# L1 attention and routed layers as one block, with two routed groups ahead of the last attend

## The chip, the cores and the metric

The kernel runs on one core of one Trainium2 chip. The metric is the device time of one execution in microseconds (us). Before the change the median of three runs is 5778.03 us, between 5777.06 and 5782.53 us.

## The reference, cut to what matters

A tower of five stages works in float32 on a state `h` of 128 samples x 128 tokens x 64 values. The change touches the seam between the second and the third stage and what they need at their start.

```python
h = tokenise(x)                                    # convolutions, pooling, self-attention
h = h + L1_attention(layernorm(h))                 # 64 pairs of samples, 8 heads, L1 distance
h = h + routed(layernorm(h), route_id, Wi, Wr, Ws, Wo)
h = h + causal_attention(layernorm(h))
h = h + experts(layernorm(h))

# L1 attention
a = softmax(-sum(|q - k|) / sqrt(d))               # d = 64, one zero logit is added
o = (a @ vf + a.T @ vb).sum(heads)
y = (o * sigmoid(1.702 * o)) @ fanin + b

# routed layers: each pair of samples has one of 16 routes
t = relu(x @ Wi.T + bi)
for l in range(2):
    t = relu(t @ (Ws[l] + Wr[l, route] + I).T + bs[l] + br[l, route])
out = t @ Wo.T + bo
```

## The kernel before

`build` keeps `h` in SBUF (partition = token) and all eight PSUM banks as `banks`, and calls five stages, one after the other. Each stage is a block: a hand-written order of instructions for each of the five engines (PE, DVE, ACT, POOL, SP), which meet at its end. Behind it `Part.end` opens a second block in which SP alone sets back every semaphore of the stage, one `sem_clear` each (line 62; 44 for L1 attention, 26 for the routed layers, 42 for the causal attention), and all engines meet again.

**L1 attention** (`l1_attention`, lines 634 to 1078). DVE first folds the weights: it makes guarded inverses of `wk_rows` (128x512) and `wk_cols` (lines 767 to 780), multiplies them into `wq` (784), sets some small tables; PE and DVE make `qsum`, and then PE makes the first q. POOL only sets four buffers to constants (754 to 757), for which DVE waits. The 64 pairs then run in a loop of 32 steps (`PERIOD`) each. In each step DVE and ACT make four tiles of |q - k| for four keys (932, 972) into `tiles`, a ring of four (`RING`), and PE sums them over the width into PSUM bank 0 or 1 (`quad`, 1002). Every eight steps a bank of 32 keys is done: DVE adds the terms (855), ACT takes the exponentials (949), DVE sums, inverts, normalises (873) and transposes (879). SP spills the result to DRAM and reads it back in two other orders, as `eT` (716) and, when the last bank of a pair is through, as `aS` (740). The table `VECTOR_AT`, `SCALAR_AT`, `TENSOR_AT` and `BANK_AT` gives the step at which each of these is placed; what lies beyond step 31 falls into the next pair's steps. Of the pair before (`prev`) PE makes v at step 1 (`make_v`, 1033, banks 4 to 7), attends at step 17 (`attend`, 1045 and 1049, bank 3), which waits for `aS`, `eT` and v, and fans in at step 25 (1056); ACT and DVE gate at 21 and 22, and DVE adds to `h` at 31 (889, 893). The last call of the steps, with `prev` = pair 63 and nothing else, is called the tail here: no tiles are made in it.

**Routed layers** (`routed_layers`, lines 1099 to 1278). SP loads the weights of the two stages that follow (1145). DVE adds the identity to the shared weights (1172), copies them as route 16 (1175), adds them to all 16 routes (1176, 128x4128) and works out the 64 route numbers (1179 to 1189). Then 16 groups of eight samples follow. For a group DVE does the layer norm (lines 80 to 89, then 94, with the root on POOL, 99), PE transposes it into bank 0 (1253), DVE copies it to `xT` (1198), PE multiplies with `wi` into banks 1 and 2 (1245), ACT applies the relu (1224), PE and ACT do two layers with the pair's own weights in banks 3 to 6 (1263, 1229), PE multiplies with `wo` into bank 7 (1273), and DVE adds the bias and adds the result to `h` (1206, 1209). POOL copies the weights of each pair's route to `own` (1162). The transposes of the next group stand between the two layers of this one, and the layer norm runs two groups ahead.

**Causal attention and experts** follow as blocks with the same kind of end.

Of the kernel before, what the change touches and what calls it, by code (L numbers as in the profile page):

```python
# [76 lines left out]

def layer_norm_start(dve, nc, n, src, b, s):
# [39 lines left out]
def tokenise(nc, A, h, PS, early, x_dram, half_dram):  # L118
# [515 lines left out]
def l1_attention(nc, A, h, PS, given, x_dram, half_dram):  # L634
# [8 lines left out]
    with ExitStack() as ctx:  # L643
# [59 lines left out]
        with nc.Block() as block:  # L703
            @block.sync
            def _(sp):
# [44 lines left out]
                pair(PAIRS - 1, 1, True)  # L750

            @block.gpsimd
            def _(pool):
# [3 lines left out]
                nc.gpsimd.memset(a[:], 1.0).then_inc(s.zeroed, 1)  # L757

            @block.vector
            def _(dve):  # L760
# [317 lines left out]
        p.end()  # L1078

def routed_weights(nc, ctx, A):

    p = Part(nc, ctx, "rtw")
    wi = p.sb("wi", [P, 2, HID])
    wr = p.sb("wr", [P, LAYERS, ROUTES + 1, HID + 1])
    ws = p.sb("ws", [P, LAYERS, HID + 1])
    wo = p.sb("wo", [P, D])
    bi = p.sb("bi", [P, 1])
    bo = p.sb("bo", [P, D])  # L1090
    ident = p.sb("ident", [P, P])
    ids = p.sb("ids", [1, PAIRS], I32)
    loads = [(wi[:], A.rt_wi), (wr[:, :, 0:ROUTES, :], A.rt_wr), (ws[:], A.rt_ws), (wo[:], A.rt_wo),
             (bi[:], A.rt_bi), (bo[:], A.rt_bo), (ident[:], A.ident), (ids[:], A.route_id)]
    return named(wi=wi, wr=wr, ws=ws, wo=wo, bi=bi, bo=bo, ident=ident, ids=ids, loads=loads,
                 loaded=p.sem("loaded"))


# [968 lines left out]
```

## Time and profile before

| | |
|---|---|
| median of 3 runs | 5778.03 us |
| profiled execution | 5776.87 us |
| its span | 5775.1 us |
| PE busy, share of the span | 5407.0 us, 94% |
| DVE busy | 5254.0 us, 91% |
| ACT busy | 5091.8 us, 88% |
| POOL busy | 161.4 us, 3% |
| mean granted TensorE clock | 0.982 |

The span runs from the first to the last instruction, and the time of the execution has 1.77 us around it. A busy share is the time in which an engine has an instruction at work. Times in rows are from the start of the span. A row of the timeline gives start, duration, engine, line, operation, output<-input with shapes, the number of instructions, and in brackets the idle time before them and who ended it. Buffer numbers are left out of names, and `l1` is shown as `l`.

### The profile page before, as it was taken

The numbers are of one execution on the slowest core, as the hardware profiler recorded it, in microseconds if no ns is written. First come the engines' busy times: TensorE is split into PE (matmuls) and PEld (weight loads), VectorE is DVE, ScalarE is ACT, GpSimd is POOL, SyncE is SP. The second block draws the span as 40 slices with busy tenths as digits, with TensorE's granted clock in tenths as the row PEclk, the third lists the DMA queues.
The fourth block names the chain that finished last, engine by engine and source line by source line (L and its number), as shares of the span: only waits on it lengthen the run. The fifth ranks groups of instructions, "written<-read, shape, count | busy, mean of one in ns | idle before, by whom it ended". The sixth has DMA issues, their size and how long they took to land. (4 is left out here: it accounts for less than half of the span.)

```text
span 5775.1 us, 133469 instructions
## 1 busy us (share of the span) xinstructions
PE 5407.0 (94%) x50178; PEld 2233.0 (39%) x50198; DVE 5254.0 (91%) x8814; ACT 5091.8 (88%) x7327; POOL 161.4 (3%) x162
## 2 busy tenths in 40 slices
PE   7969999999999999999999999999999679989878
PEld 3433333333333333333333333333333456666533
DVE  5869999999999999999999999999999669999877
ACT  2559999999999999999999999999999459999844
POOL 0100000000000000000000000000000210000020
PEclk9979999999999999999999999999999889999989
DMA  8912222222222222222222222222222100000000
GB/s 142 151 37 68 73 72 68 68 69 75 68 65 68 76 68 68 68 77 68 67 68 77 68 68 68 76 68 68 68 69 74 50 1 1 0 0 0 1 12 19
DMA packets 402341, 342.67 MB, mean 59 GB/s; under 512 B 64722, under 2 KB 373970, under 8 KB 383954
## 3 DMA queue, kind: packets, MB, share of 16 engines
q1 hardware_dynamic: 401746, 334.44, 23.0%
q8 instruction: 410, 6.72, 0.5%
q14 instruction: 185, 1.52, 0.1%
HBM read 181.14 MB, written 153.11 MB: 58 GB/s over the span
## 5 line engine op out<-in xcount | busy, mean ns | idle before, releaser
L972 ACT ACTIVATE l_tiles<-l_qs,l_nxh 128x1024 f32<-128x1024 f32 x3712 | 3897.3, 1138 | 112.8 <-PE banks L1002 90.0
L1002 PE MATMUL banks<-l_tiles,l_window 128*32 128x512 f32 x32768 | 3599.5, 594 | 55.7 <-DVE l_tiles L932 33.5
L932 DVE TENSOR_SCALAR l_tiles<-l_qs,l_xT 128x1024 f32<-128x1024 f32 x4480 | 3085.1, 745 | 79.3 <-PE banks L1002 78.6
L1002 PEld LDWEIGHTS banks<-l_tiles,l_window 128*32 128x32 f32 x32768 | 1022.0, 110 | 2488.1 <-issue 2184.4
L1458 ACT ACTIVATE ca_pr<-ca_sc,ca_nmax 128x128 f32<-128x128 f32 x1024 | 397.5, 398 | 4.7 <-DVE ca_nmax L1428 4.7
L855 DVE SCALAR_TENSOR_TENSOR banks<-banks,l_xterm,l_terms 128x128 f32<-128x128 f32 x768 | 222.7, 351 | 2.6 <-PE banks L1002 2.6
L873 DVE TENSOR_TENSOR l_a<-l_a,l_den 128x512 f32<-128x512 f32 x256 | 175.6, 686 | 44.6 <-issue 44.6
L1458 ACT ACTIVATION_READ_ACCUMULATOR ca_pr<-ca_sc,ca_nmax 128x1 f32 x1024 | 203.1, 198 | 0.0
L1523 PE MATMUL banks<-caw_ident,ca_pr 128*128 128x128 f32 x1024 | 139.9, 280 | 61.3 <-DVE ca_pr L1409 61.3
L879 DVE STREAM_TRANSPOSE l_aT<-l_a 128x512 f32<-128x512 f32 x256 | 180.3, 704 | 0.1
L862 DVE TENSOR_REDUCE l_den<-l_a 128x4 f32<-128x516 f32 x256 | 174.9, 683 | 4.1 <-ACT l_a L949 4.1
L1409 DVE SCALAR_TENSOR_TENSOR ca_pr<-ca_pr,caw_later,ca_tot 128x1024 f32<-128x1024 f32 x128 | 164.5, 1285 | 4.5
L949 ACT ACTIVATE l_a<-banks 128x512 f32<-128x512 f32 x256 | 148.6, 580 | 17.9 <-DVE banks L855 17.9
L1428 DVE TENSOR_REDUCE ca_nmax<-ca_sc 128x8 f32<-128x1024 f32 x128 | 156.2, 1220 | 4.4
L1425 DVE TENSOR_TENSOR ca_sc<-banks,caw_mask 128x1024 f32<-128x1024 f32 x128 | 156.0, 1219 | 3.4 <-PE banks L1515 2.4
L1571 PE MATMUL banks<-ca_prT,ca_v 128*64 128x128 f32 x2048 | 138.6, 277 | 20.8 <-ACT ca_prT L1481 20.7
L1538 PE MATMUL banks<-ca_xT,caw_wqk 64*128 64x256 f32 x1024 | 149.8, 412 | 7.7 <-DVE ca_k L1431 4.3
L846 DVE TENSOR_TENSOR l_v<-banks,l1w_bv 128x1024 f32<-128x1024 f32 x128 | 152.3, 1190 | 0.0
L1515 PEld LDWEIGHTS banks<-ca_k,ca_q 64*128 64x128 f32 x2048 | 130.9, 189 | 42.0 <-issue 41.6
L1515 PE MATMUL banks<-ca_k,ca_q 64*128 64x128 f32 x2048 | 143.3, 280 | 0.8 <-issue 0.8
L1523 PEld LDWEIGHTS banks<-caw_ident,ca_pr 128*128 128x128 f32 x1024 | 109.6, 141 | 84.3 <-DVE ca_pr L1409 80.7
L1045 PE MATMUL banks<-l_aS,l_v 128*64 128x128 f32 x2048 | 127.6, 278 | 15.0 <-DMA l_aS<-l_by_query 15.0
(269 smaller groups left out, 4263.8 us busy)
## 6 DMA issues: line engine op xcount, KB each, us to landing
l_bounce<-l_a SPq DMA_DIRECT2D x1024, 64.0 KB, 2.1
l_eT<-l_bounce SPq DMA_DIRECT2D x256, 256.0 KB, 3.2
l_by_query<-l_aT SPq DMA_DIRECT2D x1024, 64.0 KB, 2.4
l_aS<-l_by_query SPq DMA_DIRECT2D x64, 1024.0 KB, 4.8
tok_taps<-tok_bounce SPq DMA_DIRECT2D x96, 128.0 KB, 7.3
tok_xin<-in_x_rows_dram SPq DMA_DIRECT2D x64, 128.0 KB, 4.9
l_xT<-l_x SPq DMA_DIRECT2D x128, 64.0 KB, 4.0
tok_bounce<-tok_h SPq DMA_DIRECT2D x16, 257.0 KB, 3.6
```

The source lines that it names most:

```text
L855: nc.vector.scalar_tensor_tensor(out=logits, in0=logits, scalar=xterm[:, bank, c:c + 1], in1=terms[:, c // 2], op0=ALU.subtract, op1=ALU.add)\
L862: nc.vector.tensor_reduce(den[:, slot, :], a[:, slot, :, 0:T + 1], AX.X, ALU.add).then_inc(s.total, 1)
L873: nc.vector.tensor_tensor(e, e, spread(den[:, slot, :], 2, T), ALU.mult).then_inc(s.norm, 1)
L879: nc.vector.transpose(aT[:, slot].rearrange("p a (c k) -> p c a k", c=QUADS), a[:, slot, :, 0:T].rearrange("p c (a r) -> p c a r", r=32)). ...
L932: nc.vector.tensor_scalar(tiles[:, m, c, :], qs[:, j, :], xT[:, j, 0, key:key + 1], 0.0, ALU.subtract, ALU.max).then_inc(s.tile_vector, 1)
L972: nc.scalar.activation(tiles[:, m, c, :], qs[:, j, :], ACT.Abs, scale=0.5, bias=nxh[:, j, key:key + 1]).then_inc(s.tile_scalar, 1)
L1002: mm = nc.tensor.matmul(PS[32 * c:32 * c + 32, bank % 2, :], window[:, hh, BANK_QUADS - 1 - kq:BANK_QUADS - 1 - kq + 32], tiles[:, m, :, h ...
L1409: nc.vector.scalar_tensor_tensor(out=pr[:, e], in0=pr[:, e], scalar=later[:, 0:1], in1=spread(tot[:, e], 2, TOK), op0=ALU.mult, op1=ALU.mult)\
L1428: nc.vector.tensor_reduce(nmax[:, e], sc[:, e], AX.X, ALU.max, negate=True).then_inc(s.nmax, 1)
L1458: last = nc.scalar.activation(pr[:, e, c, :], sc[:, e, c, :], ACT.Exp, bias=nmax[:, e, c:c + 1], accum_out=tot[:, e, c:c + 1])
L1515: mm = nc.tensor.matmul(PS[:, 2 + a, hp * TOK:(hp + 1) * TOK], q[rows, kslot, hp, kb % 2, kb // 2, :], k[rows, kslot, hp, kb % 2, kb // 2, ...
L1523: mm = nc.tensor.transpose(PS[:, 4 + c // 4, (c % 4) * TOK:(c % 4 + 1) * TOK], pr[:, b % 2, c, :], ident[:])
```

## The change

1. **One block.** `routed_layers` no longer opens a block of its own. It returns functions, and `l1_and_routed` (the former `l1_attention`) calls them in its own block. There is one `Part.end` with the semaphores of both, 69 clears in all.
2. **Two groups ahead.** In the tail the routed groups 0 and 1 are placed: on PE `tensor_x(0)` at step 2 and the two `tensor_step` at steps 12 and 14, ahead of `attend` at 17; on DVE the layer norm of group 0 at steps 0 and 5, its `xT` at 8, the layer norm of group 1 at 10, and the two `vector_step` at 12 and 14; on ACT the two `scalar_step` at 12 and 14. Groups 2 to 15 follow behind the last pair's add (`rest`).
3. **Weights folded by POOL.** `shared_weights` runs on POOL, right behind its four memsets at the start of L1. The one addition over 128x4128 is now two over 128x2064.
4. **Banks.** The relu's first products use banks 0 and 1, the two layers banks 4 to 7, and both the transposes and the output use bank 2. So the transposes of a group wait until DVE has read the output of the group before the current one, and the output product waits until DVE has copied the next group's `xT`.
5. **Memory.** Buffers that aren't alive together share one tensor, `arena`, that is the ring `tiles` during L1: `tokenise`'s `xin`, `taps` and `xT`, the weights of the last two stages, and `hid`, `own` and `res` of the routed layers. So those weights are loaded by SP behind the last pair's `aS`, and POOL waits for the ring's last use before it fills `own`.

The diff, cut to its core (the bodies of the routed steps are the old ones but for the banks and the waits shown):

```diff
@@ routed_layers
+    def shared_weights(pool):
+        nc.gpsimd.memset(ln.minus_half[:], -0.5).then_inc(s.half_set, 1)
+        pool.wait_ge(given.loaded, 16 * len(given.loads))
+        nc.gpsimd.tensor_tensor(ws[:, :, 0:HID], ws[:, :, 0:HID], spread(ident[:], 1, LAYERS), ALU.add)\
+            .then_inc(s.shared, 1)
+        pool.wait_ge(s.shared, 1)
+        nc.gpsimd.tensor_copy(wr[:, :, ROUTES, :], ws[:]).then_inc(s.residual, 1)
+        for l in range(LAYERS):
+            nc.gpsimd.tensor_tensor(wr[:, l, 0:ROUTES, :], wr[:, l, 0:ROUTES, :], spread(ws[:, l], 1, ROUTES),
+                                    ALU.add).then_inc(s.residual, 1)
...
+    def pool_step(pool, n, slot):
...
+        layer_norm_root(pool, nc, f, ln, s)
+        if isinstance(f, int) and f == 0:
+            for ring in l1.used:
+                pool.wait_ge(ring, BANK_QUADS * PAIRS)
...
+    def tensor_x(pe, f):
+        pe.wait_ge(s.ln_done, f + 1)
+        pe.wait_ge(s.o, count(f - 1))
...
+    def tensor_step(pe, n, slot):
+        f = n + 1
+        pe.wait_ge(s.xT, n + 1)
+        first = isinstance(n, int) and n == 0
+        if first:
+            pe.wait_ge(l1.exp, BANKS * PAIRS)
...
+        pe.wait_ge(s.own, GP * n + GP)
+        if first:
+            pe.wait_ge(l1.v, 2 * PAIRS)
...
+        if there(f):
+            pe.wait_ge(s.xT, f + 1)
+        else:
+            pe.wait_ge(s.o, n)
...
+    def rest(eng, step):
+        with eng.Fori(1, GROUPS // 2 - 1) as i:
+            step(eng, 2 * i, 0)
+            step(eng, 2 * i + 1, 1)
+        step(eng, GROUPS - 2, 0)
+        step(eng, GROUPS - 1, 1)
@@ l1_and_routed, SP, behind the last pair
+                for ring in used:
+                    sp.wait_ge(ring, BANK_QUADS * PAIRS)
+                for weights in late:
+                    for dst, src in weights.loads:
+                        sp.dma_start(dst, src).then_inc(weights.loaded, 16)
@@ POOL, behind the memsets
+                rt.shared_weights(pool)
+                rt.pool_step(pool, -1, 1)
+                rt.pool_step(pool, 0, 0)
+                rt.pool_step(pool, 1, 1)
+                rt.rest(pool, rt.pool_step)
@@ DVE, at the head of a step
+                    tail = prev and not this
+                    if tail and at == 0:
+                        dve.wait_ge(s.added, PAIRS - 1)
+                        rt.vector_norm(dve, 0)
+                    if tail and at == 5:
+                        rt.vector_normed(dve, 0)
+                    if tail and at == 8:
+                        rt.vector_x(dve, 0)
+                    if tail and at == 10:
+                        dve.wait_ge(rt.ln_done, 1)
+                        rt.vector_norm(dve, 1)
+                    if tail and at == 12:
+                        rt.vector_step(dve, 0, 0)
+                    if tail and at == 14:
+                        rt.vector_step(dve, 1, 1)
...
+                dve.wait_ge(s.added, PAIRS)
+                rt.rest(dve, rt.vector_step)
@@ ACT
+                    if prev and not this and at in (12, 14):
+                        rt.scalar_step(act, (at - 12) // 2, (at - 12) // 2)
@@ PE
+                    if prev and not this and at == 2:
+                        rt.tensor_x(pe, 0)
+                    if prev and not this and at in (12, 14):
+                        rt.tensor_step(pe, (at - 12) // 2, (at - 12) // 2)
@@ build
+            arena = ctx.enter_context(nc.sbuf_tensor("arena", [P, RING * QUADS * HEADS * TOK], F32))
+            causal = causal_weights(nc, ctx, A, arena, 0)
+            expert = expert_weights(nc, ctx, A, arena, causal.end)
```

The order on PE behind the last tiles. In the kernel before (1033 is v, 1045 and 1049 the attend, 1056 the fan-in, 1253 the transposes and 1245 the first product of group 0):

```order
L1033 MATMUL banks<-l1w_wv,l_xT 128x512 x4
L1045 MATMUL banks<-l_aS,l_v 64x128 x16
L1049 MATMUL banks<-l_eT,l_v 64x128 x16
L1056 MATMUL banks<-l1w_fan,l_yT 128x128
L703 UNCONDITIONAL_BRANCH
L1235 UNCONDITIONAL_BRANCH
L1253 MATMUL banks<-rtw_ident,rt_ln_xn 128x128 x4
L1245 MATMUL banks<-rt_xT,rtw_wi 128x512 x2
```

In the changed kernel, from behind v on (756 are the transposes, 768 the first product, 782 a layer, 791 the output product, 1270 the attend's first half):

```order
L756 MATMUL banks<-rtw_ident,rt_ln_xn 128x128 x4
L768 MATMUL banks<-rt_xT,rtw_wi 128x512 x2
L782 MATMUL banks<-arena 128x256 x4
L756 MATMUL banks<-rtw_ident,rt_ln_xn 128x128 x4
L782 MATMUL banks<-arena 128x256 x4
L791 MATMUL banks<-rtw_wo,arena 128x64 x8
L768 MATMUL banks<-rt_xT,rtw_wi 128x512 x2
L782 MATMUL banks<-arena 128x256 x4
L756 MATMUL banks<-rtw_ident,rt_ln_xn 128x128 x4
L782 MATMUL banks<-arena 128x256 x4
L791 MATMUL banks<-rtw_wo,arena 128x64 x8
L1270 MATMUL banks<-l_aS,l_v 64x128 x16
```

Groups 0 and 1 and the transposes of group 2 stand ahead of the attend.

The order on DVE from its last two tiles of L1 on. Before (873 normalises, 879 transposes, 855 adds the terms, 862 and 867 are sum and inverse, 846 is v):

```order
L932 TENSOR_SCALAR l_tiles<-l_qs,l_xT 128x1024 x2
L873 TENSOR_TENSOR l_a<-l_a,l_den 128x4x128
L879 STREAM_TRANSPOSE l_aT<-l_a 128x4x4x32
L855 SCALAR_TENSOR_TENSOR banks<-banks,l_xterm,l_terms 128x128 x3
L862 TENSOR_REDUCE l_den<-l_a 128x4
L867 RECIPROCAL l_den<-l_den 128x4
L846 TENSOR_TENSOR l_v<-banks,l1w_bv 128x1024
```

In the changed kernel, behind the last two tiles (93 to 102 and 107 are the routed layer norm):

```order
L93 TENSOR_REDUCE rt_ln_sum<-h 128x8
L95 SCALAR_TENSOR_TENSOR rt_ln_xc<-rt_ln_sum,h 128x512
L98 TENSOR_TENSOR rt_ln_sq<-rt_ln_xc 128x512
L100 TENSOR_REDUCE rt_ln_var<-rt_ln_sq 128x8
L102 TENSOR_SCALAR rt_ln_var<-rt_ln_var 128x8
L1078 TENSOR_TENSOR l_a<-l_a,l_den 128x4x128
L1084 STREAM_TRANSPOSE l_aT<-l_a 128x4x4x32
L1060 SCALAR_TENSOR_TENSOR banks<-banks,l_xterm,l_terms 128x128 x3
L107 TENSOR_TENSOR rt_ln_xn<-rt_ln_xc,rt_ln_rstd 128x512
L1067 TENSOR_REDUCE l_den<-l_a 128x4
L1072 RECIPROCAL l_den<-l_den 128x4
L1051 TENSOR_TENSOR l_v<-banks,l1w_bv 128x1024
```

The first five, and 107, stand ahead of work of the last pair, whose normalised banks SP waits for.

The order on POOL at the start of L1 in the changed kernel; before, only the four memsets 754 to 757 (now 954 to 957) stood here:

```order
L957 MEMSET l_a 128x1056
L671 MEMSET rt_ln_minus_half 128x8
L673 TENSOR_TENSOR rtw_ws<-rtw_ws,rtw_ident 128x2x128
L676 COPY rtw_wr<-rtw_ws 128x2x129
L678 TENSOR_TENSOR rtw_wr<-rtw_wr,rtw_ws 128x2064 x2
L680 CAST rt_idf<-rtw_ids 1x64
```

DVE folds L1's weights at the same time, and waits for nothing of these but the memsets.

## Rows read from the trace of the kernel before

**Rows 1.** Busy time by stretch, all engines: L1's loop, and the seam behind it

```profile
core 0: us, PE busy (x) PEld busy (x) DVE busy (x) ACT busy (x) POOL busy (x), PEclk, DMA share, GB/s
374.50:4500.60 4126.10, 4071.64 (x39710) 1391.63 (x39710) 3980.55 (x6904) 4017.70 (x4031) 0.00 (x0) 1.00 0.26 69
4500.60:4540.60 40.00, 7.20 (x72) 6.40 (x72) 15.49 (x27) 0.48 (x2) 3.59 (x6) 0.65 0.47 147
```

**Rows 2.** Timeline of the seam between L1 attention and the routed layers

```profile
4498.71 0.88 DVE L855 SCALAR_TENSOR_TENSOR banks<-banks,l_xterm,l_terms 128x128 f32<-128x128 f32 x3 [2.57 <-PE banks L1002]
...
4503.55 1.19 DVE L846 TENSOR_TENSOR l_v<-banks,l1w_bv 128x1024 f32<-128x1024 f32 x1
...
4515.60 3.68 PE L1045 MATMUL banks<-l_aS,l_v 128*64 128x128 f32 x32 [15.04 <-DMA l_aS<-l_by_query]
...
4519.06 2.14 PE L1049 MATMUL banks<-l_eT,l_v 128*64 128x128 f32 x32
...
4521.91 0.49 PE L1056 MATMUL banks<-l1w_fan,l_yT 128*128 128x128 f32 x2 [0.70 <-DVE l_yT L884]
...
4522.76 0.29 DVE L893 TENSOR_TENSOR h<-h,l_z 128x128 f32<-128x128 f32 x1
4526.42 0.36 SPq L1145 DMA_DIRECT2D caw_wqk<-in_ca_wqk_dram  x1
...
4532.75 0.67 DVE L80 TENSOR_REDUCE rt_ln_sum<-h 128x8 f32<-128x512 f32 x1
...
4535.62 0.17 DVE L89 TENSOR_SCALAR rt_ln_var<-rt_ln_var 128x8 f32<-128x8 f32 x1
...
4537.71 0.79 DVE L94 TENSOR_TENSOR rt_ln_xn<-rt_ln_xc,rt_ln_rstd 128x512 f32<-128x512 f32 x1 [1.92 <-POOL rt_ln_rstd L99]
```

**Rows 3.** Timeline of PE, the first product of routed groups 2, 3 and 4

```profile
4561.30 1.13 PE L1245 MATMUL banks<-rt_xT,rtw_wi 64*128 64x512 f32 x4
...
4571.30 1.13 PE L1245 MATMUL banks<-rt_xT,rtw_wi 64*128 64x512 f32 x4
...
4579.62 1.13 PE L1245 MATMUL banks<-rt_xT,rtw_wi 64*128 64x512 f32 x4
```

**Rows 4.** Busy time and granted clock (PEclk, third from the end) in group 2

```profile
4561.30:4569.60 8.30, 6.93 (x27) 5.08 (x27) 4.04 (x8) 4.38 (x9) 3.49 (x5) 0.79 0.00 0
```

**Rows 5.** Timeline of routed group 3 from the next group's transposes to its output

```profile
4575.63 0.60 PE L1253 MATMUL banks<-rtw_ident,rt_ln_xn 128*128 128x128 f32 x4
...
4576.34 0.69 DVE L1198 COPY rt_xT<-banks 128x512 f32<-128x512 f32 x1 [2.03 <-PE banks L1253]
...
4577.80 1.90 PE L1273 MATMUL banks<-rtw_wo,rt_hid 128*128 128x64 f32 x16
```

**Rows 6.** Timeline at the ends of the routed layers and of the causal attention

```profile
4681.62 0.69 DVE L1209 TENSOR_TENSOR h<-h,rt_res 128x512 f32<-128x512 f32 x1
4684.25 0.10 POOL L1383 MEMSET ca_ln_minus_half<- 128x4 f32 x1 [15.82 <-SPq L1380]
...
5483.66 0.42 DVE L1438 TENSOR_TENSOR h<-h,banks 128x256 f32<-128x256 f32 x1
5487.32 0.95 POOL L1684 MEMSET ex_parts<- 128x1024 bf16 x1 [87.64 <-POOLq L58]
```

**Rows 7.** Timeline of L1's start: first fold, the long inverse, first tiles on ACT

```profile
351.61 0.43 DVE L767 TENSOR_SCALAR l_tiles<-l1w_wk_rows 128x512 f32<-128x512 f32 x1 [10.79 <-POOL l_a L757]
...
355.78 3.35 DVE L780 RECIPROCAL l1w_wk_rows<-l1w_wk_rows 128x512 f32<-128x512 f32 x1
...
374.61 6.35 ACT L972 ACTIVATE l_tiles<-l_qs,l_nxh 128x1024 f32<-128x1024 f32 x6 [22.88 <-DVE l_qs L823]
```

**Rows 8.** POOL beside DVE: timeline of the experts' start, and durations (min/median/max) of two lines

```profile
5499.40 2.35 POOL L1691 TENSOR_TENSOR h<-h,ex_ln_xn 128x1024 f32 x1 [1.56 <-DVE ex_ln_xn L94]
...
5500.35 2.47 DVE L1705 SCALAR_TENSOR_TENSOR ex_ln_xc<-ex_ln_sum,h 128x1024 f32<-128x1024 f32 x1
...
L1705 DVE SCALAR_TENSOR_TENSOR ex_ln_xc<-ex_ln_sum,h x8: 1224/1226/2468, 5490.9 to 5686.0; 128x1024 f32<-128x1024 f32 x8
...
L1162 POOL COPY rt_own<-rtw_wr x64: 397/402/875, 4537.5 to 4668.0; 128x258 f32 x64
```

More of the change, by code:

```diff
@@ L75, in count, with carve @@
     return max(value, 0) if isinstance(value, int) else value
+def carve(arena, at, shape):
+    size = 1
+    for d in shape[1:]:
+        size *= d
+    view = arena[:, at:at + size]
+    names = "abcde"[:len(shape) - 1]
+    if len(names) > 1:
+        view = view.rearrange("p (%s) -> p %s" % (" ".join(names), " ".join(names)),
+                              **{c: d for c, d in zip(names[1:], shape[2:])})
+    return view, at + size
 def layer_norm_start(dve, nc, n, src, b, s):
@@ L115, with tokenise @@
 WIDE = L1_LEN + 2
-def tokenise(nc, A, h, PS, early, x_dram, half_dram):
+def tokenise(nc, A, h, PS, early, x_dram, half_dram, arena):
     with ExitStack() as ctx:
@@ L613, in bank_due, with routed_weights @@
     return None, None
+def routed_weights(nc, ctx, A):
+    p = Part(nc, ctx, "rtw")
+    wi = p.sb("wi", [P, 2, HID])
+    wr = p.sb("wr", [P, LAYERS, ROUTES + 1, HID + 1])
+    ws = p.sb("ws", [P, LAYERS, HID + 1])
+    wo = p.sb("wo", [P, D])
+    bi = p.sb("bi", [P, 1])
+    bo = p.sb("bo", [P, D])
+    ident = p.sb("ident", [P, P])
+    ids = p.sb("ids", [1, PAIRS], I32)
+    loads = [(wi[:], A.rt_wi), (wr[:, :, 0:ROUTES, :], A.rt_wr), (ws[:], A.rt_ws), (wo[:], A.rt_wo),
+             (bi[:], A.rt_bi), (bo[:], A.rt_bo), (ident[:], A.ident), (ids[:], A.route_id)]
+    return named(wi=wi, wr=wr, ws=ws, wo=wo, bi=bi, bo=bo, ident=ident, ids=ids, loads=loads,
+                 loaded=p.sem("loaded"))
@@ L631, in l1_weights, with l1_and_routed @@
                  wk_cols=wk_cols, bq=bq, loads=loads, loaded=p.sem("loaded"))
-def l1_attention(nc, A, h, PS, given, x_dram, half_dram):
+def l1_and_routed(nc, A, h, PS, given, x_dram, half_dram, arena, at, routed, late):
     with ExitStack() as ctx:
@@ L677, in l1_attention @@
         T = TOK
+        p.mine.append(routed.loaded)
+        rt = routed_layers(nc, ctx, h, PS, arena, at, routed, named(used=used, exp=s.exp, v=s.v))
+        p.mine.extend(rt.mine)
         def x_loads(n, j):
@@ L1077, in _ @@
                 run(pe, body(step))
[L1078 to L1096, printed above, removed]
@@ L1594, with expert_weights @@
 HALF = ET // 2
[L1597 removed]
+def expert_weights(nc, ctx, A, arena, at):
     p = Part(nc, ctx, "exw")
[L1600 to L1607 removed]
+    rw, at = carve(arena, at, [P, 2 * EXPERTS])
+    w1, at = carve(arena, at, [P, EP, 2, P])
+    w2, at = carve(arena, at, [P, EP, D])
+    b1, at = carve(arena, at, [P, EP])
+    b2, at = carve(arena, at, [P, 2, HALF * D])
+    ident, at = carve(arena, at, [P, P])
+    earlier, at = carve(arena, at, [P, EXPERTS * EXPERTS])
+    select_f32, at = carve(arena, at, [P, 4, EP, P])
     loads = [(rw[:], A.ex_rw), (w1[:], A.ex_w1), (w2[:], A.ex_w2), (b1[:], A.ex_b1), (b2[:], A.ex_b2),
@@ L1930, in build @@
                 half_dram = nc.dram_tensor("l1_half", [PAIRS, P, TOK], F32, kind="Internal").ap()
-                tokenise(nc, A, h, banks, [l1, routed], x_dram, half_dram)
-                l1_attention(nc, A, h, banks, l1, x_dram, half_dram)
-            causal = causal_weights(nc, ctx, A)
-            expert = expert_weights(nc, ctx, A)
-            routed_layers(nc, A, h, banks, routed, [causal, expert])
+                tokenise(nc, A, h, banks, [l1, routed], x_dram, half_dram, arena)
+                l1_and_routed(nc, A, h, banks, l1, x_dram, half_dram, arena, expert.end, routed, [causal, expert])
             causal_attention(nc, A, h, banks, causal)
```

307 lines of the change are left out of this document (125 added, 182 removed).

## The prediction

> **What bounds the kernel now.** I first read busy time by stretch. In L1's loop PE, DVE and ACT are busy for 4072, 3981 and 4018 of 4126 us at full clock, while in the 40 us behind it PE works for 7.2 us and the clock averages 0.65 [rows 1]. The loop is bound by three engines at once, and the change leaves it alone; it acts at the loop's start, at the seam and at the next block's end. The timeline of the seam shows a chain with little work: v is added by 4504.74, the attend starts at 4515.60 when the transfer `aS` lands, the fan-in ends at 4522.40, the last add at 4523.05, the next block begins at 4526.42, DVE needs until 4532.75 for the weights, and the first transposes follow the norm's end at 4538.50 [rows 2]. Then each routed group takes 8.32 us on PE (4571.30 to 4579.62), or 10.00 us where the clock falls (4561.30 to 4571.30, at 0.79 on average) [rows 3, 4]. About 0.2% (11.6 us) is what a measurement of this kernel can tell from no change.
>
> **1. The seam.** I follow the new order in the old trace's times, up to the first product of group 2, from where both kernels do the same 14 groups.
> - The layer norm of group 0 takes 3.04 us (4532.75 to 4535.79) and the root and the handovers 1.92 us more [rows 2]. It goes ahead of bank 2's normalise, which SP waits for, and so bank 2's spill starts 3 us later. DVE had 2.57 us of idle time behind it, waiting for PE [rows 2], so its own work shifts less: the `xn` of group 0 (0.79) and the copy of `xT` (0.69 [rows 5]) push bank 3's normalise by 1.4 us. Behind SP's queue `aS` comes some 1.7 us later, at 4517.3. It is off the path by then, as follows.
> - v ends at about 4506.1. The norm of group 1 starts there, 3.04 and 1.92 us put its `xn` at 4511.1 and 0.8 us its end at 4511.9. PE waits for that inside group 0, between its two layers. This wait ends last, not the first layer's wait for v.
> - From the transposes to the end of the output product a group takes 4.07 us (4575.63 to 4579.70) [rows 5]: group 0 ends at 4516.0. Group 1 takes 8.32, to 4524.3. The attend's second half ran at 2.14 us near full clock, and its first half has as many matmuls of the same size, though it took 3.46 at the low clock [rows 2]: together 4.28, to 4528.6. From there to the fan-in's end it is 1.20 us as now (4521.20 to 4522.40) [rows 2]. The first product of group 2 starts at 4529.9 instead of 4561.30 [rows 3]: 31.4 us earlier.
> - The clock. PE now works here with gaps of up to 3 us, and in the emptier seam of the kernel before the clock averages 0.65 [rows 1]. At the low level group 1 costs 1.7 us more, as group 2 did; the attend costs 1.5 more, and the end of group 0 some 1.2 (a share of the same kind). I take 1.7 of these 4.4. **Gain 29.7 us, between 27.0 and 31.4.**
>
> **2. The steady groups.** Bank 2 now holds both transposes and output. The output product waits for the copy of `xT`, which ends at 4577.03, 0.77 us ahead of the product at 4577.80. The transposes wait for DVE's read of the output before, one operation of 0.69 that can start at 4579.70; they come at 4583.95, 8.32 behind the last ones [rows 5]. Both are hidden by work that is in the same order as before, so I cost them at nothing. If the covers were gone, each group would pay up to these two operations, 1.4 us. The clock fell in two of the 13 steps from group 2 on; one more or less is 1.7 us.
>
> **3. The ends of blocks.** From the last operation to the first of the next stage it is 3.37 us at the seam (4523.05 to 4526.42) [rows 2], 1.94 behind the routed layers (4682.31 to 4684.25) and 3.24 behind the causal attention (5484.08 to 5487.32) [rows 6]. SP clears 44, 26 and 42 semaphores there: 0.08 us each and nearly nothing beside them; 42 by this slope gives 3.22. The joint block clears 69. So the removed end of 3.37 comes back behind the routed layers, which takes 5.38 there. It was counted as gained in part 1: **cost 3.4 us**. That one block boundary less saves time by itself is not true here; what it gives is the overlap.
>
> **4. L1's start.** POOL now makes the weights while DVE folds L1's own, and ACT's first tile at 374.61 waits for that chain of DVE [rows 7]. At 2.35 us for 1024 elements [rows 8], POOL needs 0.6 for the identity, two times 4.7 for the 2064 elements, and 0.4 for the copy (its row has 0.40): 10.5 us. By the rows this isn't free. DVE's line 1705, with two inputs in SBUF, takes 1.23 us, but 2.47 where POOL's addition (5499.40 to 5501.75) ran into it: it ended 1.2 us behind POOL's end, as if it had stood still until then [rows 8]. Of DVE's chain, seven operations of 128x512 stand ahead of the inverse at 355.78 [rows 7], with 4.2 us of work in all. POOL's next addition is always ready, so it comes in at the first handover between two of them, and each of POOL's two long additions holds up one DVE operation; the inverse (3.35, one input) that could run beside them starts only later. I take **10.0 us of cost**: POOL's 10.5 less the first operation (0.43), which starts with it. Bounds: 0, if DVE always goes first; 7.1, if the inverse covers 3.35; 11.7, if the seven small route operations (under 0.2 each) are in the way too. Nothing here can become faster.
>
> The Trainium skill says of this, in *SBUF — State Buffer*, "Who interferes with whom", that the two engines share a port pair as an exclusive lock held for a whole instruction, also against scalar operations in a two-port mode. By it nearly all of POOL's 10.5 us would fall on the chain; were only the operations of two SBUF inputs held, some 0.8 us less. It speaks against this change, and the trace's 2.47 agrees with it.
>
> **5. At nothing.** The late weights are issued from about 4512 on, 17 of them, behind `aS`, and the causal attention starts 130 us later; their cover is the routed layers. DVE's 6.3 us of weight work at the seam are inside part 1. POOL's copies to `own` beside DVE's `xn` cost a tenth each, as now. The arena changes addresses alone.
>
> **Sum.** -29.7 + 3.4 + 10.0 = -16.3 us on the profiled 5776.87: 5760.6. The median of the runs is 1.16 us above the profiled time: **5761.7 us**, 0.28% less.
>
> **The rivals.**
> - *A, DVE goes first at L1's start.* POOL waits instead: its copy takes 0.875 us once where 0.402 is usual [rows 8], so DVE can hold up POOL as well. For it: DVE's operation is issued as early as POOL's. Against: DVE's are a chain with a gap behind each. Then part 4 costs 0 to 1, and the time is 5751.7 to 5752.7. The same page of the Trainium skill says that the order of issue decides who blocks. Chance 0.15.
> - *B, the clock stays low over the whole tail and falls twice more in the routed groups*, since PE works in pieces with gaps, as in the seam now [rows 1]. Part 1 gives 27.0, two more falls cost 3.4, part 4 is at 11.7: 5778.0 - 27.0 + 3.4 + 3.4 + 11.7 = 5769.5, within 0.2% of now. Chance 0.14.
> - *C, bank 2 ties PE and DVE together, and it is slower.* If `xT` were copied only behind one operation of the layer norm (0.67), and the output's read likewise, each group would pay 0.69 + 0.69 + 0.67 + 0.67 = 2.7 us: over 14 groups 38, and 5761.7 + 38 = 5800. It decides from 2.0 us a group on (28 us). Against: 0.77 us and over 3 us of slack [rows 5]. Chance 0.03.
> - *D, the groups don't fit ahead of the attend*: PE waits for something of DVE or `own` in group 1 as well, and the first product of group 2 comes 5 us later still. 5766.7, within 0.2% by a hair. Chance 0.07.
>
> **How the numbers follow.** My forecast has 0.61. Its own range is 5755 to 5768: -31.4 + 3.4 + 7.1 - 1.7 and -27.0 + 3.5 + 11.7 + 1.7, from 5778.0. For 8 in 10 the range takes in A, down to 5751, and most of B, up to 5769. Faster by over 0.2% (below 5766.5) is nearly all of the forecast, 0.59, and A: 0.74. B, D and the forecast's upper edge are the same: 0.22. Slower, with C and what I don't see: 0.04.
>
> **What would show it.** Part 4: POOL's two additions of about 4.7 us each within 352 to 365, DVE operations of 0.43 or 0.69 there that take up to 5 us, and ACT's first tile near 384.6 instead of 374.6. Part 1: from L1's first tile on ACT to the first product of group 2, 4157 us instead of 4186.7; the attend starts on PE some 9 us later than now, released by nothing of a DMA; PE waits in group 0 for `xn`. Part 2: groups at 8.32 and 10.00 as before. Part 3: 5.4 us behind the routed layers. The prediction is wrong if the fold of L1 isn't longer (A), if groups take over 8.5 us at full clock (C), or if group 1 ends over 10 us behind group 0 (B, D).

## The result and the profile after

The changed kernel takes 5760.47 us, the median of 8 runs (5754.73 to 5771.11); the kernel before took 5779.94 beside it (5776.55 to 5783.16, 8 runs). The ratio is 0.9969, 95% interval 0.996 to 0.9978. The profiled execution took 5761.96 us, its span is 5760.0, against 5775.1 before. Busy: PE 5413.5 us, DVE 5255.6, ACT 5096.7, POOL 175.0; the mean clock is 0.985.

Both profiled executions, cut at the same places. *First stage* is all ahead of L1's first fold on DVE; *fold* goes from there to ACT's first tile; *loop* on to the last v on PE; *seam* on to the first product of routed group 2; *groups* on to the end of the last routed add; *gap* on to the next stage's first operation; *rest* on to the end.

| us | first stage | fold | loop | seam | groups | gap | rest | span |
|---|---|---|---|---|---|---|---|---|
| before | 351.61 | 23.00 | 4123.96 | 62.73 | 121.01 | 1.94 | 1090.87 | 5775.12 |
| changed | 356.89 | 31.26 | 4123.52 | 31.94 | 119.52 | 4.31 | 1092.51 | 5759.95 |
| difference | +5.28 | +8.26 | -0.44 | -30.79 | -1.49 | +2.37 | +1.64 | -15.2 |

**L1's start**, timeline of the changed kernel, DVE and POOL, then ACT's first tile:

```profile
356.78 0.72 POOL L673 TENSOR_TENSOR rtw_ws<-rtw_ws,rtw_ident 128x256 f32<-128x256 f32 x1
356.89 0.89 DVE L972 TENSOR_SCALAR arena<-l1w_wk_rows 128x512 f32<-128x512 f32 x1 [10.74 <-POOL l_a L957]
357.56 0.47 POOL L676 COPY rtw_wr<-rtw_ws 128x258 f32<-128x258 f32 x1
357.81 0.77 DVE L974 TENSOR_TENSOR arena<-arena,l1w_wk_rows 128x512 f32<-128x512 f32 x1
358.00 8.95 POOL L678 TENSOR_TENSOR rtw_wr<-rtw_wr,rtw_ws 128x2064 f32<-128x2064 f32 x2
358.62 4.29 DVE L976 TENSOR_SCALAR arena<-arena 128x512 f32<-128x512 f32 x1
362.94 4.55 DVE L978 TENSOR_TENSOR l1w_wk_rows<-l1w_wk_rows,arena 128x512 f32<-128x512 f32 x1
...
367.53 0.43 DVE L980 TENSOR_SCALAR arena<-arena 128x512 f32<-128x512 f32 x1
367.99 0.69 DVE L982 TENSOR_TENSOR l1w_wk_rows<-l1w_wk_rows,arena 128x512 f32<-128x512 f32 x1
...
388.15 2.19 ACT L1196 ACTIVATE arena<-l_qs,l_nxh 128x1024 f32<-128x1024 f32 x2 [31.14 <-DVE l_qs L1028]
```

The same operation appears twice with the same shape, one input each: L976 takes 4.29 us beside POOL's first long addition, L980 takes 0.43 behind the second. L978 takes 4.55, where its like L982 takes 0.69. The excess of the four operations beside POOL is 0.46 + 0.08 + 3.86 + 3.86 = 8.26 us, which is the whole growth of the fold. POOL is slowed a little too: its two additions take 8.95 us together, and 8.33 in an experiment below where they don't meet this work of DVE.

**The seam**, timeline from the last v on PE (L1258) to the first product of group 2 (L768 at 4543.61), for comparison with [rows 2]:

```profile
4511.67 1.99 PE L1258 MATMUL banks<-l1w_wv,l_xT 64*128 64x512 f32 x8
4513.09 0.80 DVE L107 TENSOR_TENSOR rt_ln_xn<-rt_ln_xc,rt_ln_rstd 128x512 f32<-128x512 f32 x1
4513.94 0.66 PE L756 MATMUL banks<-rtw_ident,rt_ln_xn 128*128 128x128 f32 x4 [0.28 <-DVE rt_ln_xn L107]
...
4516.48 1.13 PE L768 MATMUL banks<-rt_xT,rtw_wi 64*128 64x512 f32 x4 [1.88 <-DVE rt_xT L719]
...
4519.07 3.75 PE L782 MATMUL banks<-arena 128*128 128x256 f32 x8 [1.46 <-ACT arena L740]
...
4524.52 1.12 PE L756 MATMUL banks<-rtw_ident,rt_ln_xn 128*128 128x128 f32 x4 [1.70 <-DVE rt_ln_xn L107]
...
4525.61 0.34 SPq L935 DMA_DIRECT2D l_aS<-l_by_query  x1
...
4530.39 1.13 PE L768 MATMUL banks<-rt_xT,rtw_wi 64*128 64x512 f32 x4
...
4538.78 1.97 PE L1270 MATMUL banks<-l_aS,l_v 128*64 128x128 f32 x32
4540.58 1.92 PE L1274 MATMUL banks<-l_eT,l_v 128*64 128x128 f32 x32
4543.19 0.49 PE L1281 MATMUL banks<-l1w_fan,l_yT 128*128 128x128 f32 x2 [0.70 <-DVE l_yT L1089]
4543.61 1.13 PE L768 MATMUL banks<-rt_xT,rtw_wi 64*128 64x512 f32 x4
```

A row without brackets did not wait. So PE waits for `xn` of group 1 inside group 0 (1.70 us); behind it there is only a wait of 1.46 us for ACT inside group 1, as every group has it, until the gate. The attend starts 27.1 us behind v, where it was 17.0 (4498.57 to 4515.60), and no transfer releases it. `aS` is issued at 4525.61; in the kernel before it landed 4.8 us behind its issue (4510.80 to 4515.60), so by an estimate it is there at 4530.4, as group 0 ends. The stretch, placed to v as [rows 1] is and in the same view:

```profile
4513.70:4553.70 40.00, 30.57 (x194) 23.68 (x194) 25.68 (x43) 15.58 (x32) 13.16 (x19) 0.87 0.49 154
```

PE works for 30.6 of 40 us (7.2 before), and the clock averages 0.87 (0.65 before). Part of the seam is still at the low level of the two (1.2 GHz): the layer at 4519.07 takes 3.75 us for 8 matmuls, 1.97 later on.

**The groups and the end behind them.** Of the 13 steps from 4543.61 on twelve take 8.33 us and the last 8.39; the two steps of 10.00 us [rows 3] have no like in this execution. But the clock falls once behind the last step, in group 15: the 16 matmuls of its layers take 5.38 us, and 3.71 in the trace of the first experiment below. So the groups as a whole are only 1.49 us shorter. The copy of `xT` and the output product of group 2, and the gap behind the routed layers, for comparison with [rows 5, 6]:

```profile
4548.65 0.69 DVE L719 COPY rt_xT<-banks 128x512 f32<-128x512 f32 x1 [3.30 <-PE banks L756]
...
4550.12 1.89 PE L791 MATMUL banks<-rtw_wo,arena 128*128 128x64 f32 x16
4551.94 1.13 PE L768 MATMUL banks<-rt_xT,rtw_wi 64*128 64x512 f32 x4
...
4662.44 0.69 DVE L735 TENSOR_TENSOR h<-h,arena 128x512 f32<-128x512 f32 x1
4667.44 0.71 PEld L1524 LDWEIGHTS banks<-arena 128*128 128x128 f32 x4 [5.90 <-issue]
```

### The profile page after: what moved, and what is told of

It is laid out like the page before. It is cut to its first block and busy times, and to the rows that moved or that the text cites. A ratio compares the mean times of both kernels' runs of the same rounds, so it can differ in the third digit from the quotient of the medians.

```text
span 5760.0 us, 133488 instructions
## 1 busy us (share of the span) xinstructions
PE 5413.5 (94%) x50198; PEld 2235.0 (39%) x50198; DVE 5255.6 (91%) x8804; ACT 5096.7 (88%) x7326; POOL 175.0 (3%) x173
## 5 line engine op out<-in xcount | busy, mean ns | idle before, releaser
L1196 ACT ACTIVATE arena<-l_qs,l_nxh 128x1024 f32<-128x1024 f32 x3712 | 3903.3, 1151 | 117.1 <-PE banks L1227 85.7
L1227 PE MATMUL banks<-arena,l_window 128*32 128x512 f32 x32768 | 3600.3, 594 | 54.7 <-DVE arena L1152 34.5
L1152 DVE TENSOR_SCALAR arena<-l_qs,l_xT 128x1024 f32<-128x1024 f32 x4480 | 3085.1, 745 | 79.0 <-PE banks L1227 78.1
L1227 PEld LDWEIGHTS banks<-arena,l_window 128*32 128x32 f32 x32768 | 1023.8, 110 | 2485.9 <-issue 2171.7
L1552 PE MATMUL banks<-arena,ca_pr 128*128 128x128 f32 x1024 | 140.2, 279 | 61.3 <-DVE ca_pr L1438 61.3
L1438 DVE SCALAR_TENSOR_TENSOR ca_pr<-ca_pr,arena,ca_tot 128x1024 f32<-128x1024 f32 x128 | 164.5, 1285 | 4.5
L1454 DVE TENSOR_TENSOR ca_sc<-banks,arena 128x1024 f32<-128x1024 f32 x128 | 156.0, 1219 | 4.1 <-PE banks L1544 3.2
L1567 PE MATMUL banks<-ca_xT,arena 64*128 64x256 f32 x1024 | 149.8, 412 | 7.1 <-DVE ca_k L1460 3.8
L112 POOL TENSOR_TENSOR rt_ln_rstd<-rt_ln_var,rt_ln_minus_half 128x8 f32<-128x8 f32 x16 | 26.5, 1656 | 4219.2 <-DVE rt_ln_var L102 4219.2
L1552 PEld LDWEIGHTS banks<-arena,ca_pr 128*128 128x128 f32 x1024 | 110.0, 141 | 84.4 <-DVE ca_pr L1438 80.5
```

What stands on the lines that cost most here:

```text
L1152: nc.vector.tensor_scalar(tiles[:, m, c, :], qs[:, j, :], xT[:, j, 0, key:key + 1], 0.0, ALU.subtract, ALU.max).then_inc(s.tile_vector, 1)
L1196: nc.scalar.activation(tiles[:, m, c, :], qs[:, j, :], ACT.Abs, scale=0.5, bias=nxh[:, j, key:key + 1]).then_inc(s.tile_scalar, 1)
L1227: mm = nc.tensor.matmul(PS[32 * c:32 * c + 32, bank % 2, :], window[:, hh, BANK_QUADS - 1 - kq:BANK_QUADS - 1 - kq + 32], tiles[:, m, :, h ...
L1438: nc.vector.scalar_tensor_tensor(out=pr[:, e], in0=pr[:, e], scalar=later[:, 0:1], in1=spread(tot[:, e], 2, TOK), op0=ALU.mult, op1=ALU.mult)\
L1552: mm = nc.tensor.transpose(PS[:, 4 + c // 4, (c % 4) * TOK:(c % 4 + 1) * TOK], pr[:, b % 2, c, :], ident[:])
```

## The experiments

Times stand beside those of the kernel before on the same chip. Where an experiment has one run, its verdict rests on stages of its trace.

| us | fold | loop | seam | gap | time, median (runs) | before beside it |
|---|---|---|---|---|---|---|
| weights not added | 23.57 | 4128.89 | 30.12 | 4.30 | 5747.21 (1) | 5778.27 (7) |
| POOL behind the fold | 22.99 | 4128.58 | 31.94 | 4.62 | 5756.35 (4) | 5778.27 |
| weights in `tokenise` | 23.00 | 4127.21 | 31.73 | 4.09 | 5754.15 (4) | 5778.27 |
| none ahead | 31.25 | 4129.55 | 52.92 | 4.31 | 5789.75 (1) | 5778.27 |
| before, with POOL's weights | 31.22 | 4128.92 | 56.68 | 1.73 | 5785.55 (1) | 5785.14 (10) |
| 43 more semaphores | 31.25 | 4129.33 | 30.11 | 6.73 | 5760.31 (1) | 5785.14 |
| cleared early | 22.98 | 4133.14 | 30.08 | 1.68 | 5748.81 (4) | 5785.14 |
| changed, again | 31.25 | 4128.97 | 30.11 | 4.31 | 5763.07 (6) | 5785.14 |
| before, again | 22.99 | 4125.09 | 61.92 | 1.94 | 5770.66 (1) | 5777.59 (1) |
| one ahead | 31.26 | 4126.02 | 32.08 | 4.31 | 5762.48 (1) | 5777.59 |

### L1's start: who stands in whose way

**Weights not added.** The changed kernel without POOL's two long additions; the shared weights are then missing from the 16 routes.

```diff
-        for l in range(LAYERS):
-            nc.gpsimd.tensor_tensor(wr[:, l, 0:ROUTES, :], wr[:, l, 0:ROUTES, :], spread(ws[:, l], 1, ROUTES),
-                                    ALU.add).then_inc(s.residual, 1)
```

> The changed kernel without POOL's two additions of 2064 elements (the shared weights are not added to the 16 routes). Measured from DVE's first fold to ACT's first tile of L1: 23.00 us in the kernel before, 31.26 in the changed one. Theory (POOL's additions hold up DVE's operations for their whole length): the two additions take 8.95 us together, so this stretch falls to 23.0 to 24.0, and no DVE operation of the fold takes over 1 us. Rival (the fold is longer because of something else that the joint block does at its start, such as later semaphores or other addresses): it stays above 28 us.

The rival is out: the fold is back at 23.57 us: the two additions account for 7.7 of the 8.26, and POOL's shorter operations for the rest.

**POOL behind the fold.** The same work of POOL, behind a wait for the end of DVE's fold.

```diff
         pool.wait_ge(given.loaded, 16 * len(given.loads))
+        pool.wait_ge(l1.folded, FOLDS)
         nc.gpsimd.tensor_tensor(ws[:, :, 0:HID], ...
```

> The changed kernel, with POOL's weights held back until DVE's own fold is through. Theory: POOL's 10 us of work fall beside the 9 us in which DVE mostly waits for PE, so the stretch from the first fold to ACT's first tile is 23.0 to 24.5 us instead of 31.26, and the whole is 7 to 8 us faster than the changed kernel: near 5752.5. Rival (what is left of POOL's work runs into DVE's first tiles, and the ring of tiles passes it on to PE): the stretch is short, but PE's first 100 us of the loop are 3 to 8 us longer, and nothing is gained.

The ratio is 0.9956 (0.9939 to 0.9972), and the fold takes 22.99 us. Its timeline, DVE and POOL:

```profile
369.55 8.33 POOL L679 TENSOR_TENSOR rtw_wr<-rtw_wr,rtw_ws 128x2064 f32<-128x2064 f32 x2
370.33 1.23 DVE L1022 COPY arena<-banks 128x1024 f32<-128x1024 f32 x1 [1.79 <-PE banks L1208]
...
375.65 0.29 DVE L1024 COPY l_qsum<-banks 128x128 f32<-128x128 f32 x1 [4.09 <-PE banks L1216]
...
377.60 1.22 DVE L1029 TENSOR_TENSOR l_qs<-banks,l1w_bq 128x1024 f32<-128x1024 f32 x1 [1.59 <-PE banks L1241]
```

POOL's additions still run beside work of the critical chain, but now DVE's operations there read from PSUM (`banks`): L1022, a copy of 1024 elements, takes 1.23 us in the middle of the first addition, and 1.22 in the changed kernel, where nothing of POOL's runs beside it. L1029 meets only the last 0.3 us of the second. It isn't POOL at work as such that holds DVE up, but what DVE's operation works on meanwhile. The rival is out too: the first v of the loop starts 68.24 us behind ACT's first tile, and 68.03 in the changed kernel. The median is 3.9 us above the 5752.5 expected; the changed kernel did not run on this chip, so what the repair gives is read from the fold alone.

**Weights in `tokenise`.** POOL makes them in the first stage, behind its first root (over 128x3, for the convolutions' scale) and ahead of the first layer norm, where it has nothing else to do.

```diff
+                fold_routed(nc, pool, early[1], s)
...
-                rt.shared_weights(pool)
```

> The changed kernel, with POOL's weights made in the first stage, where POOL is idle for 90 us. Theory: the stretch of L1's fold is 23.0 us as in the kernel before, the first stage is no longer, and the whole is 8.3 us faster than the changed kernel: near 5752. Rival (POOL's additions hold up DVE there instead, where DVE and PE take turns): the first layer norm of the first stage comes 4 to 10 us later, and the gain is under 4 us.

The ratio is 0.9954 (0.9937 to 0.997), the fold 23.00. The two places for the work can't be told apart by their times; both give back the 8.3 us at L1's start. The first layer norm's root comes at 110.16 us, within the spread shown further down, so DVE isn't visibly held up here instead.

**Before, with POOL's weights.** The kernel before with this one part of the change: the weights made by POOL at L1's start instead of by DVE at the seam.

```diff
                 nc.gpsimd.memset(a[:], 1.0).then_inc(s.zeroed, 1)
+                fold_routed(nc, pool, routed, s)
...
-                nc.vector.tensor_tensor(wr[:, :, 0:ROUTES, :], ...
```

> The kernel before, with only the weights of the routed layers moved to POOL at the start of L1, two blocks and all groups behind the attend as before. Theory: the stretch from DVE's first fold to ACT's first tile is 31.3 us instead of 23.0, and the seam from the last v to the first product of group 2 falls from 62.7 by the 6.3 us of DVE's weight work to 56.4, so that the whole is 2 us slower than the kernel before, which one execution can't show but the two stretches can. Rival (what held DVE up in the changed kernel needs its joint block or its arena): the fold takes 23 to 24 us.

The fold grows by 8.22 us and the seam shrinks by 6.05 (62.73 to 56.68; 5.2 by the second trace of the kernel before): the move by itself costs 2.2 to 3.0 us more than it gives. At its seam, on DVE, the last add to `h` and the routed layer norm have nothing between them but the block's end:

```profile
4539.31 0.29 DVE L921 TENSOR_TENSOR h<-h,l_z 128x128 f32<-128x128 f32 x1
...
4543.24 0.69 DVE L80 TENSOR_REDUCE rt_ln_sum<-h 128x8 f32<-128x512 f32 x1 [3.64 <-PEq L58]
```

### The seam: what the groups ahead are worth

**None ahead.** One block, but groups 0 and 1 behind the last add, like the others.

```diff
-                    if tail and at == 12:
-                        rt.vector_step(dve, 0, 0)
-                    if tail and at == 14:
-                        rt.vector_step(dve, 1, 1)
...
-                    if prev and not this and at in (12, 14):
-                        rt.tensor_step(pe, (at - 12) // 2, (at - 12) // 2)
...
+                rt.tensor_step(pe, 0, 0)
+                rt.tensor_step(pe, 1, 1)
                 rt.rest(pe, rt.tensor_step)
```

> The changed kernel, with groups 0 and 1 behind the last pair's add instead of ahead of the attend: one block, nothing moved across. Measured from ACT's first tile of L1 to the first product of group 2: 4186.7 us in the kernel before, 4155.5 in the changed one. Theory (the removed block end gives 3.4 us, the weights made early 6.3, and the two groups ahead the rest of the 31.2): 4186.7 - 9.7 = 4177, and the whole 21 us slower than the changed kernel, at 5782. Rival (the joint block is what gives most): below 4165, and the whole under 5770.

The seam is 52.92 us: 9.8 less than before (the block's end and DVE's weights), and 21.0 more than with the groups ahead. Of the 30.8 us some two thirds are overlap. The whole was expected at 5782 and took 5789.75 in its one run: its first stage (356.98 us) and its loop are 11.0 us longer together than in the trace of the kernel before, and neither has to do with this edit. In this trace the attend waits for `aS` again, and the norm of group 0 follows the last add:

```profile
4534.84 3.68 PE L1262 MATMUL banks<-l_aS,l_v 128*64 128x128 f32 x32 [15.07 <-DMA l_aS<-l_by_query]
...
4548.24 1.11 PE L756 MATMUL banks<-rtw_ident,rt_ln_xn 128*128 128x128 f32 x4 [6.54 <-DVE rt_ln_xn L107]
```

**One ahead.** Group 0 alone stands ahead of the attend, group 1 behind the last add.

```diff
-                    if prev and not this and at in (12, 14):
+                    if prev and not this and at == 12:
                         rt.tensor_step(pe, (at - 12) // 2, (at - 12) // 2)
...
+                rt.tensor_step(pe, 1, 1)
                 rt.rest(pe, rt.tensor_step)
```

> The changed kernel with group 0 alone ahead of the attend, and group 1 behind the last add. From the last v to the first product of group 2 it is 31.9 us with two groups ahead and 52.9 with none. Theory, each group placed ahead gives its own length or so (the prediction's working, 21.0 for two): half of it, 42.4 us. Rival, what is worth something is only to fill PE until `aS` lands: in the changed kernel `aS` was issued 13.9 us behind v and takes 4.9, so it lands at v + 18.8, and the attend started only at v + 27.1, waiting for nothing but group 1. Then the attend starts at v + 19 and takes 3.9, the gate and the fan-in 2.6, group 1 8.3: group 2 at v + 33 to 34.

The rival has it: 32.08 us with one group ahead, 31.94 and 30.11 with two. The like to compare it with is 31.94: in both traces the two layers of group 0 run at the low clock (3.75 and 3.39 us here, 3.75 and 3.30 there), where the second takes 1.90 in the trace of 30.11. Its timeline, PE and SP's queue:

```profile
4508.58 1.99 PE L1258 MATMUL banks<-l1w_wv,l_xT 64*128 64x512 f32 x8
...
4522.60 0.34 SPq L935 DMA_DIRECT2D l_aS<-l_by_query  x1
...
4525.56 1.89 PE L791 MATMUL banks<-rtw_wo,arena 128*128 128x64 f32 x16
4527.44 1.97 PE L1270 MATMUL banks<-l_aS,l_v 128*64 128x128 f32 x32
...
4531.85 0.49 PE L1281 MATMUL banks<-l1w_fan,l_yT 128*128 128x128 f32 x2 [0.70 <-DVE l_yT L1089]
4532.27 1.13 PE L768 MATMUL banks<-rt_xT,rtw_wi 64*128 64x512 f32 x4
...
4540.66 1.13 PE L768 MATMUL banks<-rt_xT,rtw_wi 64*128 64x512 f32 x4
```

The product at 4532.27 is group 1's, the one at 4540.66 group 2's. The attend follows group 0's output product with no wait, 18.9 us behind v: one group fills the time until `aS` is there. The second group only stands on the other side of the attend. It might be worth something if the spill took longer; no run shows that.

So the first group gives 20.8 us (52.92 to 32.08), and the second 0.1. The 20.8 are more than the 15.07 us that PE waited for `aS`, since what stood behind the attend went with the group. Without a group ahead it is 13.40 us from the attend's start to group 0's transposes (4534.84 to 4548.24), with the norm's chain in it, and 14.07 from there to group 1's first product (4562.31). With one ahead the attend starts 1.80 us later, and the next group's product follows 4.83 behind its start: 13.40 + 14.07 - 4.83 - 1.80 = 20.84.

### The end of the block

**43 more semaphores.** They are never used, only set back at the end of the joint block.

```diff
         p.mine.extend(rt.mine)
+        spare = [p.sem(f"spare{m}") for m in range(43)]
```

> The changed kernel with 43 semaphores more, used by nobody, which SP clears with the other 69 behind the routed layers. The gap from the last add to the first instruction of the next stage was 3.37, 1.94 and 3.24 us for 44, 26 and 42 clears before, and 4.32 for 69 in the changed kernel, where 0.08 us a clear gave 5.4. Theory (0.08 us each, and the 69 were helped by something else): 4.32 + 3.4 = 7.7. Rival (a clear costs some 0.05 and the gap has a part that isn't a clear): 6.2 to 6.6. Second rival (the gap isn't set by the clears): 4.3 to 5.

The gap grows from 4.31 to 6.73 us, 0.056 for each. The same slope lies between 26 clears (1.94) and 69 (4.31): 0.055. The other traces fit it with 65 clears (weights in `tokenise`, 4.09), 22 (before, with POOL's weights, 1.73) and 21 (the next experiment, 1.68). The one that doesn't is "POOL behind the fold": 4.62 with 69 clears, where one step of POOL's at the block's end takes 0.40 us (0.09 in the changed kernel).

**Cleared early.** The version with the weights in `tokenise`, and SP sets back L1's 44 semaphores while the routed groups run, so that 21 are left for the end.

```diff
+                sp.wait_ge(rt.o, 4)
+                for sem in ours:
+                    sp.sem_clear(sem)
```

> The changed kernel with the weights made in the first stage (as in the run before of that kind), and with the 44 semaphores of L1 cleared by SP during the routed groups, once the output of group 3 is read, so that 21 clears are left at the end of the joint block. Theory: the gap behind the routed layers falls from 4.3 to 1.6 to 2.0 us, and the whole is 2.5 us faster than with the clears at the end: near 5751.5. Rival (the gap isn't set by the clears): 4 us or more.

The gap is 1.68 us with these 21. The median is 5748.81 us, ratio 0.9941 (0.9924 to 0.9957), the lowest median of a version that computes everything. Over "weights in `tokenise`" (ratio 0.9954, on another chip) only the gap shows the gain, 4.09 to 1.68 us; the intervals of the ratios overlap. On the same chip the changed kernel took 5763.07 (0.9967, 0.9955 to 0.9979), and no run of the one overlaps a run of the other (5742.84 to 5757.57, 5758.56 to 5767.97). The two repairs explain 8.3 + 2.6 = 10.9 of the 14.3 us between the medians; the rest is within the spread of the runs.

### What varies without the change

**Changed, again.** The changed kernel once more, unedited, on another chip.

> The changed kernel once more, on the chip of these runs. Theory: 5760, and the same stages as in its first trace: 31.3 us for the fold, 4124 to 4130 for L1's loop, 32 for the seam, 8.33 a group, 4.3 for the gap. The first layer norm of the first stage starts at 106 to 112, as the first stage is unchanged and only its clock rises at another moment. Rival (the arena makes the first stage slower): 110 to 112 in every run of the changed kernel and 106 in every run of the kernel before.

The fold and the gap return (31.25, 4.31), and the seam is 30.11 us, within the other traces' 30.1 to 32.1. The first stage takes 350.06 us here and 356.89 in the first trace, the loop 4128.97 and 4123.52. One step of 10.01 us is back among the groups. Over all traces the loop is 4123.52 to 4133.14 us long; what moves it was not looked into, and no run rules out that the changed kernel adds a little.

**Before, again.**

> The kernel before once more, unchanged, on another chip. In the first trace of it the first layer norm's root in `tokenise` came at 105.93 us and L1's first fold at 351.61; in the changed kernel's first trace at 112.04 and 356.89, though nothing ahead of them was to change. Theory, that TensorE's clock rises at another moment in each execution: this trace shows another pair of values, anywhere from 106 to 112 and 350 to 357, as the kernels after it did (106.3, 110.5, 109.4), and the rest of the table stands: fold 23.0, seam 60 to 63. Rival, that the shared arena makes the first stage of the changed kernel longer: 105.9 and 351.6 again, within 0.5.

The first stage is 346.14 us, 5.5 less than in the first trace of the same kernel. The root of the first layer norm, on POOL, in this trace:

```profile
102.44 1.64 POOL L99 TENSOR_TENSOR tok_ln_rstd<-tok_ln_var,tok_ln_minus_half 128x8 f32<-128x8 f32 x1 [86.79 <-DVE tok_ln_var L348]
```

and in the changed kernel's:

```profile
112.04 1.64 POOL L112 TENSOR_TENSOR tok_ln_rstd<-tok_ln_var,tok_ln_minus_half 128x8 f32<-128x8 f32 x1 [96.39 <-DVE tok_ln_var L361]
```

In three traces with the buffers of before it comes at 102.4, 105.9 and 110.0; in nine with the shared arena between 106.3 and 112.4. Which of these it is follows TensorE's clock. The same products of PE, in this trace and in the changed kernel's:

```profile
78.96 1.09 PE L464 MATMUL banks<-tok_taps,tok_w 48*64 48x512 f32 x8
```

```profile
79.11 1.98 PE L477 MATMUL banks<-arena,tok_w 48*64 48x512 f32 x8
```

Here PE has been at the higher of its two levels since about 70 us, there it comes to it at about 94. Traces in which the clock rises at the same point agree, whatever their buffers. It rises at about 72 us, and is low once more from 79 to 86, in the first trace of the kernel before (root at 105.93) and in two with the arena (106.26 both). It rises at 88.8 us in the kernel before with POOL's weights (110.01), and at 87.8 and 88.0 in two with the arena (109.40 and 109.56). So the arena costs the first stage nothing up to this point, within 0.4 us, and from here to L1's first fold it takes 240.7 to 245.5 us in nine traces with it and 243.7 to 245.7 in three without. The 5.28 us in the first table are the clock's and not the arena's: 6.11 of difference are there already at this root.

## Why the prediction was right or wrong

The forecast's time, 5761.7 us, is 1.2 us from the measured median, and its case is the one that came. That the two agree so closely is in part luck: the median of the kernel before came out 1.9 us higher over its eight runs than over the first three, the forecast's difference was 16.3 us where 19.5 were measured, and its terms are off in both directions.

- **Part 1, the seam: right in size and in its waits, wrong on what the second group is worth; 29.7 us taken, 30.8 measured.** PE waits for `xn` of group 1 in group 0 as said, and the attend is released by nothing; measured from v, it comes 10.1 us later than before, where the forecast had some 9. The low clock cost what was taken for it in one piece: group 0 from the transposes to its end takes 5.87 us (4524.52 to 4530.39), not 4.07. The attend up to the next product takes 4.83, not 5.5, since the fan-in runs into group 2's product. What the working did not see is that group 1 ahead gives nothing: it let the attend wait for group 1 while by its own times `aS` landed only 1.3 us behind group 0's end (4517.3 and 4516.0), and called that off the path. `aS` is issued 1.7 us later than before, as said. With one group ahead 0.1 us of the gain is lost. (The steps of this part add up to 31.5 us, not 31.4.)
- **Part 2, the groups: right.** 8.33 us a step, the copy of `xT` 0.78 us ahead of the output product. The number of steps of 10.00 us is 0 and 1 in the two traces of the changed kernel, 2 and 1 in those of the kernel before, as the prediction left room for.
- **Part 3, the block's end: mechanism right, size off.** 0.08 us a clear, with nearly nothing beside them, was read from gaps that differ in more than the clears. In the trace the clears lie 0.053 to 0.056 us apart in all of them, but in the two longer gaps (44 and 42 clears) there is one step of 0.40 and one of 0.38 us among them, and a few short ones beside it, that the gap with 26 lacks; what holds SP there stays open. A clear costs 0.055 us and the rest of a gap 0.5: the gap is 4.31 us instead of 5.4, and the removed end comes back at 2.4 instead of 3.4.
- **Part 4, L1's start: mechanism right, 10.0 us taken, 8.26 measured.** Each long addition of POOL held up one operation of DVE. The term was set to POOL's whole work less one operation. But DVE's held operations start with POOL's additions or behind them and lose only the rest of them, 3.86 us each; two operations got through beside POOL's short ones for 0.54 us together; and POOL took 4.5 for an addition, not 4.7. (In [rows 8] DVE's L1705 ended 1.07 us behind POOL's end, not 1.2, which changes nothing of the argument.) That a one-input operation would not wait, as the 7.1 us bound supposed for the inverse, was not put to the test at the inverse, which came behind; L976, which has one input, did wait. The Trainium skill, in *SBUF — State Buffer*, "Who interferes with whom", says that the port pair is an exclusive lock and that scalar operations in a two-port mode take part in it; by that rule L976's 4.29 us is to be expected, and the trace agrees.
- **The sum.** The three terms came to -16.3; measured in the traces they are -30.8 + 2.4 + 8.3 = -20.2 (rounded from the first table), and -21.6 with the groups' -1.5. The medians differ by 19.5 and, on the other chip, 22.1 us, close to these. The profiled execution shows only -15.2, because its first stage and its last two stages were 6.9 us longer, the first by the moment at which the clock rose. A sum that is tested against one execution alone would have looked better than it was.
- **The rivals.** A falls by the fold's +8.26, which came in six traces (31.22 to 31.26 us). B and D fall by the seam. C falls by the groups at 8.33.

## What to carry to other kernels

Work placed ahead of a wait gains as long as it fills that wait, and nothing behind it: the first group gave 20.8 us, the second 0.1. Read when the awaited transfer lands, and place just enough to reach it. Work given to an idle POOL is not free where DVE works in SBUF at the same time; look for a place where DVE reads PSUM or has nothing critical, since here the same additions cost 8.3 us at one place and none at two others. And merging two blocks moves their semaphores' clears to the later end; they left the path here when SP, idle during the groups, did them earlier.

## What was not expected of the hardware

- A DVE copy from PSUM ran at 1.23 us for 1024 elements in the midst of 8.33 us of POOL additions (1.22 with none beside it), while a 128x512 operation from SBUF to SBUF grew from 0.43 to 4.29 us beside the same additions.
- Setting back a semaphore costs SP 0.055 to 0.056 us, over a range from 21 to 112 of them, beside some 0.5 us that a block's end takes anyway.
- Twelve executions of a first stage that is the same but for its buffers, and in two kernels for POOL's work in it, spread by 10.8 us (346.14 to 356.98). Up to its first layer norm it follows the moment at which TensorE's clock rises, between 70 and 95 us.
